# A transformer decoder layer: another order of work in the block between self attention and cross attention

**Profiler page.** The page is one execution under the profiler, slowest core; times in us unless marked ns, Lnnn a source line. Parts: engine busy times, 40 slices in busy tenths (PEclk is TensorE's granted clock), DMA queues, the critical chain, the costliest instruction groups (busy, mean ns, idle before and its releaser), DMA issues. The chain is left out here.

```text
span 1444.2 us, 24375 instructions
## 1 busy us (share of the span) xinstructions
PE 1184.4 (82%) x9267; PEld 568.8 (39%) x9267; DVE 1003.6 (69%) x2028; ACT 739.4 (51%) x1533; POOL 516.7 (36%) x289
## 2 busy tenths in 40 slices
PE   5768899899999856789999999989898999684444
PEld 3522223343223344334444444444444443462233
DVE  6679988788876174477576676757575752386978
ACT  3135777677778753124444434444444455246752
POOL 8000000000000061035766666666767689310004
PEclk8879999999999976899999999999999999797866
DMA  3710003020000060530312213130404006200001
GB/s 106 162 49 1 1 1 48 2 49 1 1 1 2 2 234 16 160 70 14 103 26 77 59 59 79 59 79 14 125 14 115 24 1 228 60 1 0 0 1 59
DMA packets 34491, 76.06 MB, mean 53 GB/s; under 512 B 5242, under 2 KB 17952, under 8 KB 33991
## 3 DMA queue, kind: packets, MB, share of 16 engines
q1 hardware_dynamic: 34182, 74.23, 18.8%
q0 software_dynamic: 192, 0.27, 0.2%
HBM read 47.10 MB, written 27.37 MB: 52 GB/s over the span
## 5 line engine op out<-in xcount | busy, mean ns | idle before, releaser
L1254 POOL TENSOR_TENSOR total<-total,xprobs 128x1410 f32<-128x1410 f32 (+12 forms) x160 | 399.7, 2498 | 238.4 <-ACT xprobs L1315 233.5
L1315 ACT ACTIVATE xprobs<-psum 128x193 f32<-128x193 f32 (+5 forms) x560 | 224.1, 428 | 328.4 <-PE psum L1489 175.9
L533 DVE TENSOR_REDUCE mx<-psum 128x2 f32<-128x1024 f32 (+3 forms) x320 | 328.1, 1062 | 67.2 <-PE psum L584 36.4
L514 ACT ACTIVATE probs<-psum 128x512 f32<-128x512 f32 (+3 forms) x640 | 295.7, 537 | 147.0 <-PE psum L630 86.3
L1374 DVE CUSTOM_DVE_ANT_0 xjunk<-psum,contraction_rows 128x512 f16<-128x512 f32 (+3 forms) x448 | 239.1, 583 | 72.4 <-PE psum L1439 41.2
L625 PE MATMUL psum<-contraction_rows 64*128 64x512 f16 (+3 forms) x640 | 174.9, 354 | 23.5 <-ACT probs L514 14.0
L1466 PE MATMUL psum<-xprobs,v_st 128*64 128x193 f32 (+5 forms) x1120 | 181.5, 439 | 8.7 <-ACT xprobs L1315 8.2
L1434 PE MATMUL psum<-KHL,QHH 128*128 128x512 f16 (+3 forms) x448 | 146.9, 348 | 31.6 <-DMA middle<-xdense_qk 18.1
L576 PE MATMUL psum<-contraction_rows 64*128 64x512 f16 (+3 forms) x640 | 147.2, 365 | 29.8 <-DVE mx L533 25.9
L1484 PE MATMUL psum<-QHH,KHL 128*128 128x193 f16 (+5 forms) x560 | 165.1, 301 | 3.1 <-ACT xprobs L1315 2.9
L1485 PE MATMUL psum<-contraction_rows,middle 128*128 128x193 f16 (+5 forms) x560 | 163.8, 297 | 0.0
(11 more groups left out here) (200 smaller groups left out, 1589.4 us busy)
## 6 DMA issues: line engine op xcount, KB each, us to landing
xdense_qk<-middle SPq DMA_DIRECT2D x32, 400.2 KB, 4.2
QHH<-xdense_qk SPq DMA_DIRECT2D x16, 400.2 KB, 7.3
KHL<-xdense_qk SPq DMA_DIRECT2D x16, 400.2 KB, 7.2
contraction_rows<-dense_qk SPq DMA_DIRECT2D x48, 128.0 KB
contraction_rows<-att_x SPq DMA_DIRECT2D x5, 800.5 KB, 8.8
contraction_rows<-xdense_qk SPq DMA_DIRECT2D x8, 400.2 KB, 10.4
middle<-xdense_qk SPq DMA_DIRECT2D x8, 400.2 KB, 11.6
att_x<-middle SPq DMA_DIRECT2D x7, 448.0 KB, 3.0
```

The lines of the kernel that those rows point to most:

```text
L514: nc.scalar.activation(probs[:, i % SETS, j, q0:], s_ps(n)[:, q0:], ACT.Exp, scale=1.0 / SELF_ONE).then_inc(exp_done, 1)
L533: nc.vector.tensor_reduce(mx[c][:, j:j + 2, t, i], pair(n)[:, :, 0:keys], AX, ALU.max).then_inc(aux_used, 1)
L1254: nc.gpsimd.tensor_tensor(total[0:rows, c, :, q0:n], total[0:rows, c, :, q0:n], probs[0:rows, i % SETS, :, q0:n], ALU.add).then_inc(sum_do ...
L1315: nc.scalar.activation(probs[0:rows, i % SETS, h, lo:hi], s_ps(n)[0:rows, 0:hi - lo], ACT.Exp, scale=1.0 / XONE).then_inc(exp_done, 1)
```

**Old kernel.**

- device time, median of 3 runs: 1445.83 us (1444.64 to 1450.62)
- the profiled execution: its time / its span: 1445.97 us / 1444.2 us
- busy over the span: PE, DVE, ACT, POOL: 82%, 69%, 51%, 36%
- the block, from PE's first transpose to PE's first cross projection: 507.51 to 573.97 us of the span
- PE busy in 530 to 540 us, granted clock: 0.41 us, 0.69
- PE busy in 540 to 550 us, granted clock: 5.17 us, 0.80
- PE busy in 550 to 560 us, granted clock: 6.46 us, 0.55
- PE busy in 560 to 570 us, granted clock: 9.40 us, 0.60
- mean granted TensorE clock, whole span: 0.931

**Task.**

```python
x = _layernorm(x + self_attn(x, Wq, bq, Wk, bk, Wv, bv, Wf, bf))     # out @ Wf + bf at its end
x = _layernorm(x + cross_attn(x, ctx_1024, mask, xWq, xWkv, xWo, xbo))
x = _layernorm(x + ffn(x, w1, conv_w, conv_b, w2))
# cross_attn: 16 heads of 64; q from x, k and v from ctx_1024; key mask and causal mask.
# A query that sees no valid key gets the mean of all values: mean(ctx @ Wv) @ Wo + bo.
```

**Modification.** On PE the products with Wf of sets 2 and 3 stand ahead of the turns of sets 0 and 1, the mean of the context stands between the turns of sets 1 and 2, and the mean of the values behind the turns of set 3. ACT and DVE follow that order: the context's first four copies ahead of the first norm, the sums of the third and fourth set ahead of the low parts of sets 0 and 1, the flags behind the low parts of set 3. The load of `added_rows` moves from the end of this block to the end of the cross attention's.

```diff
--- before.py
+++ after.py
@@ -751,7 +751,7 @@
         wo_hi, wo_lo = sem("wo_hi"), sem("wo_lo")
         summed, means, means_used = sem("summed"), sem("means"), sem("means_used")
         flags_set, flags_T, flags_copied, flags_out = sem("flags_set"), sem("flags_T"), sem("flags_copied"), sem("flags_out")
-        added_hi, added_set, added_out, added_in = sem("added_hi"), sem("added_set"), sem("added_out"), sem("added_in")
+        added_hi, added_set, added_out = sem("added_hi"), sem("added_set"), sem("added_out")
         masked, row_ready, keys_ready = sem("masked"), sem("row_ready"), sem("keys_ready")
 
         attn_units = [(i, kd) for i in range(4) for kd in range(KD)]
@@ -788,11 +788,9 @@
                 sp.wait_ge(added_hi, 2)
                 sp.wait_ge(added_set, 2)
                 sp.dma_start(d.added.rearrange("(o r) c -> o r c", o=1), added[:, :, :]).then_inc(added_out, 16)
-                sp.wait_ge(added_out, 16)
-                sp.dma_start(m.added_rows[:, :], d.added).then_inc(added_in, 16)
                 sp.wait_ge(x1_out, 64)
                 sp.wait_ge(flags_out, 16)
-                sp.wait_ge(added_in, 16)
+                sp.wait_ge(added_out, 16)
                 sp.wait_ge(rows_in, 64)
 
             @block.gpsimd
@@ -865,13 +863,24 @@
                         split_matmuls(nc, y_ps(t), lambda q, k: attnT[:, q, k, tok],
                                       lambda q, k: m.wf16[:, q, k, :], KD).then_inc(n.y_ready, 1)
 
-                for b in range(4):
-                    project(b)
-                    context(2 * b)
-                    context(2 * b + 1)
-                    if b:
-                        for t in cross_of(b - 1):
-                            turn(t)
+                def turns(b):
+                    for t in cross_of(b):
+                        turn(t)
+
+                project(0)
+                context(0)
+                context(1)
+                project(1)
+                context(2)
+                context(3)
+                project(2)
+                context(4)
+                context(5)
+                turns(0)
+                project(3)
+                context(6)
+                context(7)
+                turns(1)
                 pe.wait_ge(ones_set, 2)
                 pe.wait_ge(summed, XKT - 1)
                 pe.wait_ge(n.y_used, TOK)
@@ -879,6 +888,8 @@
                     last = nc.tensor.matmul(m_ps[:, kd:kd + 1], c_sum[:, P * kd:P * kd + P], ones[:, :],
                                             start=True, stop=True)
                 last.then_inc(means, 1)
+                turns(2)
+                turns(3)
                 pe.wait_ge(flags_set, 1)
                 nc.tensor.transpose(flags_ps, flags[:, :], m.ident16).then_inc(flags_T, 1)
                 pe.wait_ge(means_used, 1)
@@ -889,8 +900,6 @@
                         last = nc.tensor.matmul(v_ps[:, i:i + 1], w32[:, kd, at:at + P], mean_c[:, kd:kd + 1],
                                                 start=(kd == 0), stop=(kd == KD - 1))
                 last.then_inc(means, 1)
-                for t in cross_of(3):
-                    turn(t)
                 pe.wait_ge(means_used, 2)
                 pe.wait_ge(wo_in, 16)
                 for i in range(XP):
@@ -923,38 +932,36 @@
                         at = P * (t - XT0)
                         nc.scalar.activation(m.x1T[:, 0, :, at:at + P], xT_ps(t), ACT.Copy).then_inc(x1_hi, 1)
 
-                context_hi(0)
-                context_hi(1)
+                for u in range(4):
+                    context_hi(u)
                 norm_scale(nc, act, n, 0, lambda t: x1[:, t])
-                context_hi(2)
-                context_hi(3)
                 weight_hi(0)
-                norm_scale(nc, act, n, 1, lambda t: x1[:, t])
-                weight_hi(1)
-                turned_hi(0)
                 context_hi(4)
                 context_hi(5)
-                weight_hi(2)
-                norm_scale(nc, act, n, 2, lambda t: x1[:, t])
-                weight_hi(3)
-                turned_hi(1)
+                norm_scale(nc, act, n, 1, lambda t: x1[:, t])
+                turned_hi(0)
+                weight_hi(1)
                 context_hi(6)
                 context_hi(7)
-                weight_hi(4)
+                norm_scale(nc, act, n, 2, lambda t: x1[:, t])
+                turned_hi(1)
+                weight_hi(2)
+                weight_hi(3)
                 norm_scale(nc, act, n, 3, lambda t: x1[:, t])
-                turned_hi(2)
-                weight_hi(5)
                 act.wait_ge(means, 1)
                 nc.scalar.activation(mean_c[:, :], m_ps, ACT.Copy, scale=1.0 / SX).then_inc(means_used, 1)
-                act.wait_ge(flags_T, 1)
-                nc.scalar.activation(m.flags_T, flags_ps, ACT.Copy).then_inc(flags_copied, 1)
+                turned_hi(2)
+                weight_hi(4)
+                weight_hi(5)
+                turned_hi(3)
                 act.wait_ge(wo_in, 16)
                 nc.scalar.activation(m.wo_hi, wo32[:, :, :], ACT.Copy, scale=WS).then_inc(wo_hi, 1)
                 act.wait_ge(bo_in, 16)
                 nc.scalar.activation(added[:, 2], bo[:, :], ACT.Copy, scale=WS).then_inc(added_hi, 1)
+                act.wait_ge(flags_T, 1)
+                nc.scalar.activation(m.flags_T, flags_ps, ACT.Copy).then_inc(flags_copied, 1)
                 act.wait_ge(means, 2)
                 nc.scalar.activation(mean_v[:, :], v_ps, ACT.Copy).then_inc(means_used, 1)
-                turned_hi(3)
                 act.wait_ge(means, 3)
                 nc.scalar.activation(added[:, 0], u_ps, ACT.Copy, scale=WS).then_inc(added_hi, 1)
 
@@ -995,21 +1002,22 @@
                 stats(0)
                 stats(1)
                 weight_low(0)
+                stats(2)
                 x1_lows(cross_of(0))
-                stats(2)
                 weight_low(1)
+                stats(3)
+                x1_lows(cross_of(1))
                 weight_low(2)
                 dve.wait_ge(keys_in, 16)
                 nc.vector.scalar_tensor_tensor(out=keys[:, :], in0=mask, scalar=-NO_KEY, in1=keys[:, :],
                                                op0=ALU.mult, op1=ALU.add).then_inc(keys_ready, 1)
-                x1_lows(cross_of(1))
-                stats(3)
+                weight_low(3)
+                x1_lows(cross_of(2))
                 dve.wait_ge(keys_ready, 1)
                 nc.vector.tensor_reduce(first_key[:, :], keys[:, :], AX, ALU.min).then_inc(keys_ready, 1)
-                weight_low(3)
+                x1_lows(cross_of(3))
                 dve.wait_ge(keys_ready, 2)
                 nc.vector.tensor_scalar(flags[:, :], m.token_past, first_key[:, 0:1], None, ALU.is_lt).then_inc(flags_set, 1)
-                x1_lows(cross_of(2))
                 weight_low(4)
                 weight_low(5)
                 dve.wait_ge(wo_hi, 1)
@@ -1020,7 +1028,6 @@
                 dve.wait_ge(added_hi, 1)
                 nc.vector.scalar_tensor_tensor(out=added[:, 3], in0=bo[:, :], scalar=WS, in1=added[:, 2],
                                                op0=ALU.mult, op1=ALU.subtract).then_inc(added_set, 1)
-                x1_lows(cross_of(3))
                 dve.wait_ge(added_hi, 2)
                 nc.vector.scalar_tensor_tensor(out=added[:, 1], in0=u_ps, scalar=WS, in1=added[:, 0],
                                                op0=ALU.mult, op1=ALU.subtract).then_inc(added_set, 1)
@@ -1204,6 +1211,7 @@
                     sp.wait_ge(flags_one, 1)
                     for row in range(2):
                         sp.dma_start(m.flag_rows[row:row + 1, :], d.flags.rearrange("(o t) q -> o (t q)", o=1)).then_inc(flags_in, 16)
+                    sp.dma_start(m.added_rows[:, :], d.added).then_inc(flags_in, 16)
                     sp.dma_start(m.x2[:, :, :], d.x1).then_inc(x1_back, 16)
                     sp.wait_ge(att_out[1], 16 * (XP - 1))
                     sp.dma_start(m.att_of[XP - 2][:, :, 63:63 + SX], d.att_x[XP - 2]).then_inc(att_back, 16)
@@ -1228,7 +1236,7 @@
                         lay_out(p + 2)
                 bring_back()
                 sp.wait_ge(att_back, 16 * (XP - 1))
-                sp.wait_ge(flags_in, 32)
+                sp.wait_ge(flags_in, 48)
                 sp.wait_ge(x1_back, 16)
 
             @block.gpsimd
```

**After the run.** New time over old: 0.9928, so faster.

The changed kernel took 1437.82 us (median of 5 runs, 1432.44 to 1438.61) against 1445.83 us before. The ratio to the runs of before on the same chip is 0.9928, 95% interval 0.9909 to 0.9946. A second comparison, run with the last experiment, gave 0.9939 (0.9920 to 0.9959), 1435.52 us against 1445.06. So the kernel is 0.6 to 0.7% faster, 8 to 10 us, clear of its uncertainty. The profiled execution of the changed kernel was the fastest of its five runs, that of before lay at the median, so the two traces differ by more (13.5 us) than the kernels do.

The account below looks back on a forecast made before the run. No engine was full; a chain of hand-overs between self and cross attention, ending at 573.97 us, was taken as the bound. Gains 2.3 + 2.1 + 1.5 = 5.9 us, less 0.6, gave 1440.5 us, range 1436.5 to 1444.5.

Parts of the forecast that it names:

- within 0.5%: Whole kernel: time changes by less than half a per cent either way, chance 0.73; faster 0.24, slower 0.03.
- DVE would gain 3.4 us and lose 5.1 us up to the flags: DVE before the flag write: 3.41 us wait goes, eight low parts (3.2) and two bank waits (1.9) come.
- the value means' products would start 2.3 us earlier: PE, after the flags: these products (6.99 us) start at about 553.2 instead of 555.47 us.
- The sum: DVE up to the flag write: 550.98 + 3.2 + 1.9 - 3.4 gives 552.7 us.
- The product with Wo would follow the value means at 0.5 us, worth 2.1 us: PE's tail: output-weight products start 0.5 us after the value means, not 2.6, with no turned tiles between; 2.1 us saved.
- another term: PE's start of the value means' products, set by the later flag write: some 2.3 us earlier, net.
- The load behind its store would save 1.5 us: Block's end: load issued at 572.15 after the last store moves away; the store's landing still ends the block; 1.5 us.
- 0.6 us to be taken off, for stalls not seen and for a clock that may come back later: Deduction from the 5.9 us gain: unseen stalls between engines, and PE's clock rising later against the projections' start; 0.6 us.
- The engines after the block do the same work, so the earlier start carries to the end: After the block, from the cross projections on: work unchanged, so the block's gain should reach the kernel's end.
- Slower, with the turned tiles held until 562 us: DVE's long operations delay turns, 12 us of products follow; block ends near 577, kernel 1449 us; slower by over 0.5%: 0.03.

Follow-up runs that it names:

- the last experiment: The whole change, unaltered, run and traced once more beside runs of the kernel before: 1435.52 us against 1445.06, ratio 0.9939 (0.9920 to 0.9959).

**Why the prediction was partly wrong.**

The prediction was 1440.5 us, with "within 0.5%" the likeliest. The kernel took 1437.8 us, inside the range of 1436.5 to 1444.5, but 0.6 to 0.7% faster. The direction was right; the forecast of a change too small for half a per cent was wrong.

**The main cause of the measured gain is two things.** First, the output products of sets 2 and 3 and their LayerNorm sums stand ahead of the turned tiles. DVE no longer stands idle ahead of those sums: a wait of 3.41 us for ACT's copy of the first turned tile and four of 1.40 us in all for PE are gone. This order alone, in the kernel before, wrote the flags, on which the rest of the block waits, 4.7 us earlier (38.74 instead of 43.47 us from the block's start), cut the block from 66.46 to 62.16 us and the kernel by 0.25%, some 3.6 us (interval 0.05 to 0.45%). Second, on top of it, the small load left the block's end: the same kernel with the load moved too was 0.49% faster than before, some 7.1 us, and the whole change with only the load put back was 0.30% faster, some 4.3 us, against 8 to 10 us with it. So the load's move is worth 3.5 to 6 us in the new order, though the first pair's intervals overlap (0.9955 to 0.9995 and 0.9930 to 0.9972). In the traces 1.3 to 1.5 us of it is a shorter gap on PE, and 1.7 us or more the first 24 cross projections, which stayed at the full clock.

Point by point, from the first pair of traces:

- *DVE would gain 3.4 us and lose 5.1 us up to the flags, so nothing was gained up to there, and the value means' products would start 2.3 us earlier.* This is the first step that missed. Counted from the block's start, the flags were written at 43.39 us instead of 43.47, and not 1.7 us later, and the value means started 4.1 us earlier (43.87 instead of 47.96 us); that they would follow the flags by 0.5 us, where they had stood 4.5 us behind them, was right. The sum had only the longest wait in it. It left out four waits of 1.40 us in all ahead of the fourth set's sums, a DVE chain that began 1.0 us earlier, mostly since ACT copied the context first, and a key masking of 1.82 instead of 2.35 us. Three new waits for ACT of 0.38, 0.68 and 0.52 us took some of that back; some 0.4 us of the 1.8 us is left unexplained.
- *The product with Wo would follow the value means at 0.5 us, worth 2.1 us.* The gap went from 2.57 to 0.27 us, as said, but little of that is a gain of its own. With the value means left ahead of the last turned tiles and all else changed, they started 1.8 us earlier, the gap stayed at 2.57 us, and the block took 58.74 us, against 58.79 with them moved. With the load in the block in both, their move made them start 1.2 us later and the block 0.6 us shorter (61.59 against 62.16 us). The prediction credited the closed gap and charged the later start to another term, so the closed gap as a term was sound, but as the worth of that edit it is too large by 1.2 to 1.8 us.
- *The load behind its store would save 1.5 us.* The gap from the product with Wo to the next block went from 3.88 to 2.62 us, 1.26 us.
- *0.6 us to be taken off, for stalls not seen and for a clock that may come back later.* This step had the wrong sign, and is the second that missed. In the three traces with a gap of 3.88 to 4.07 us the granted clock fell to 0.50 in it or behind it, and the first 24 projections took 5.93 us twice and 6.95 once. In the five with a gap of 2.62 to 2.64 us it stayed at 1.00, and they took 4.24 or 4.25 us. How safe the shorter gap is stays open: in the whole change with the load put back the clock was at half 2.6 us into the gap, in the other two only after PE had resumed. The time from the next block's start to the first product of queries and keys (the first score) fell from 33.56 to 31.70 us, 1.86 us that the sum lacked. The Trainium skill ("TensorE: Matmul & The Clock Gate", section "What's actually happening") states that a clock gate is set by how busy PE has been recently; the traces agree, with 0.50 after the longer gap and 1.00 after the shorter.
- *The engines after the block do the same work, so the earlier start carries to the end.* It held: some 9.5 us up to the first score against 8 to 10 us in the kernel's time.

The sum forecast was 5.9 less 0.6, 5.3 us. Measured were 4.1 + 2.3 + 1.3 = 7.7 us in the block and 1.9 us behind it, 9.5 us.

*Slower, with the turned tiles held until 562 us*, did not come: the last of them ended at 549.6 us.

The load's gain does not stand alone. With only the load moved in the old order the clock stayed full and the tail was 1.2 us shorter, yet the kernel was as fast as before (ratio 0.9994, 0.9974 to 1.0014). In its trace, of one of the slowest of ten runs, the value means started 3.0 us later. There a POOL operation of 128x4 elements took 3.46 us and ended with DVE's key masking, and the norm of the third set waited for it. In the new order only one weight operation of 1.23 us stands in that place, and POOL's operations lasted 1.31 us at most. Moving the key masking behind the fourth set's sums as well moved the stall there (1.66 us) and put the masking's own 1.8 us on the path to the flags, with no gain in time (ratio 0.9996), so it doesn't show what the stall costs. How often the old order meets the long stall, and so how much of the gain is its absence, stays open: of two traces of the kernels with the old DVE order, one had it.

**What to carry to other kernels.**

When an engine's order changes, add up every wait of the stretch that goes or comes, not the longest alone; here 1.4 us of short waits, a 1.0 us earlier start and 1.6 us of new waits were left out, and the forecast of the stretch was off by 1.8 us. Price a short gap on PE together with the matmuls behind it: 1.3 us less waiting kept 24 matmuls at 4.25 instead of 5.93 us. Don't credit an edit with a gap that it closes by pushing its own work back; the kernel without that edit is the test. And when an operation is moved to test a stall, see that its own time does not land on the path: here it did, and the test said nothing.

**What the runs showed of the hardware.**

- A gap of 2.6 us on PE left its granted clock at full in five traces, one of 3.9 to 4.1 us brought it to half in three: in two of them 4.7 and 5.3 us after PE's last product, when PE had resumed, in the third 2.6 us after it.
- The moment at which the clock rises differs between runs of the same instructions: the 16 matmuls with Wo took 5.02 to 5.04 us in two traces of the changed kernel and 6.30 us with only a DMA put back behind them. So a difference of 1 us in such a tail need not be an effect of an edit.
- POOL operations of 128x4 elements, 0.20 or 0.23 us alone, lasted 1.2 to 3.5 us beside DVE operations that read two tensors from SBUF, and ended within 0.1 us of them. The longest lasted over three DVE operations in a row; with the same operations before the change it got in between two of them, at 0.59 us.
